# Graph layer: a block's h term kept in PSUM with its bias as a one-row product

**Profile.** The page is one execution under the profiler, slowest core; times in us unless marked ns, Lnnn a source line. Parts: engine busy times, 40 slices in busy tenths (PEclk is TensorE's granted clock), DMA queues, the critical chain, the costliest instruction groups (busy, mean ns, idle before and its releaser), DMA issues.

```text
span 1111.4 us, 21040 instructions
## 1 busy us (share of the span) xinstructions
PE 809.8 (73%) x4997; PEld 630.5 (57%) x4997; DVE 653.9 (59%) x1791; ACT 263.9 (24%) x534; POOL 798.1 (72%) x844
## 2 busy tenths in 40 slices
PE   2058877778777777877877777776677788778796
PEld 1026655556556565655655665565565566556575
DVE  7867755555654655655555555555554456555576
ACT  5853211111111111211111111111111112111126
POOL 6757777777777777777777777777777777777710
PEclk9989989898998988998898898999998889988898
DMA  9966544545555555555454455545555454445415
GB/s 314 355 193 178 168 126 133 153 134 145 147 146 148 144 145 146 146 146 146 118 151 132 143 146 144 147 147 147 144 145 146 145 144 138 126 139 148 139 42 231
DMA packets 106698, 171.59 MB, mean 154 GB/s; under 512 B 17997, under 2 KB 76089, under 8 KB 106585
## 3 DMA queue, kind: packets, MB, share of 16 engines
q0 software_dynamic: 39408, 107.66, 33.6%
q1 hardware_dynamic: 66089, 62.76, 18.1%
q10 hardware_dynamic: 1088, 0.00, 0.1%
HBM read 156.72 MB, written 13.64 MB: 153 GB/s over the span
## 4 chain that ended last, share of the span: by engine, by line
POOL 44%; issue 26%; PE 12%; DMA 10%; ACT 3%; DVE 3%; DVEq 0%; POOLq 0%; ACTq 0%; SPq 0%
POOL ring L612 41%; DMA ring<-h_rows,idx 10%; PE bank L704 5%; PE bank L728 3%; PE bank L721 2%; ACT y_t L916 2%; POOL raw L548 1%; PE bank L714 1%; POOL ring L548 1%; POOL acc L548 1%; PE bank L715 1%; ACT acc L898 1%; DVE acc L1115 1%; DVE early_stats L972 0%; DVE acc L1131 0%
## 5 line engine op out<-in xcount | busy, mean ns | idle before, releaser
L612 POOL DMA_INDIRECT ring<-h_rows,idx x765 | 739.1, 966 | 238.5 <-issue 224.9
L704 PE MATMUL bank<-ring,sel 128*64 128x257 f32 x1556 | 236.9, 424 | 242.5 <-DMA ring<-h_rows,idx 213.3
L1115 DVE TENSOR_TENSOR acc<-acc,bank 128x189 f32 x416 | 145.8, 350 | 301.1 <-PE bank L715 168.6
L704 PEld LDWEIGHTS bank<-ring,sel 128*64 128x64 f32 x1556 | 108.8, 144 | 315.7 <-issue 174.7
L879 ACT ACTIVATE grp<-bank 128x257 f32<-128x257 f32 x208 | 80.3, 386 | 763.7 <-PE bank L715 750.6
L728 PE MATMUL bank<-acc,w 128*128 128x182 f32 (+2 forms) x840 | 159.7, 338 | 0.2 <-ACT acc L906 0.2
L721 PE MATMUL bank<-acc,w 128*128 128x182 f32 (+2 forms) x840 | 157.1, 342 | 0.0
L721 PEld LDWEIGHTS bank<-acc,w 128*128 128x128 f32 x840 | 147.0, 214 | 0.0
L728 PEld LDWEIGHTS bank<-acc,w 128*128 128x128 f32 x840 | 142.4, 208 | 0.5 <-ACT acc L906 0.4
L714 PE MATMUL bank<-ident,grp 128*128 128x128 f32 x416 | 101.9, 331 | 17.5 <-DVE acc L1115 17.5
L714 PEld LDWEIGHTS bank<-ident,grp 128*128 128x128 f32 x416 | 45.5, 153 | 111.7 <-issue 100.3
(11 more groups left out here) (107 smaller groups left out, 579.3 us busy)
## 6 DMA issues: line engine op xcount, KB each, us to landing
acc<-first_sums SPq DMA_DIRECT2D x34, 819.0 KB, 6.6
ring<-h_rows,idx POOLq DMA_INDIRECT x765
raw<-h_rows SPq DMA_DIRECT2D x640, 1.0 KB
thr<-h_rows SPq DMA_DIRECT2D x640, 1.0 KB
xh<-in_x SPq DMA_DIRECT2D x12, 512.0 KB, 10.8
h_rows<-y_t SPq DMA_DIRECT2D x12, 512.0 KB
h_rows_sb<-h_rows SPq DMA_DIRECT2D x33, 182.0 KB
out<-xh SPq DMA_DIRECT2D x11, 512.0 KB
```

The lines of the kernel that those rows point to most:

```text
L612: pool.indirect_dma_start(out=to[:, 0:D], out_offset=None, in_=h_dram, in_offset=bass.IndirectOffsetOnAxis(ap=idx[:, b, q * TILES + t:q * ...
L704: last = pe.matmul(group_ps[q % 2][u * COLS:(u + 1) * COLS, :], sel[:, q % 2, t, :], rows, start=(v == 0), stop=(v == RUN_TILES - 1), tile ...
L1115: dve.tensor_tensor(to, to, turned[:, :, u, 0:SEL].rearrange("p h (v n) -> p v h n", v=SUMS), ALU.add).then_inc(added, 1)
```

**Starting point.**

- median of 3 runs: 1114.06 us (1113.97 to 1115.65)
- profiled execution: 1113.25 us
- its span: 1111.4 us
- busy: PE, PEld, DVE, ACT, POOL: 809.8, 630.5, 653.9, 263.9, 798.1 us
- chain that ended last: POOL 44%, issue 26%, PE 12%, DMA 10%, ACT 3%, DVE 3%
- L612, gathers from h: minimum, median, maximum: 940, 946, 1337 ns
- L1127, L1130, L1131 (three operations of a value), 105 each: 55.0, 55.2, 56.1 us
- L879 (copy of a group) and L898 (shift of the sums), ScalarE: 80.3, 61.3 us

**Computes.**

```
h = relu(layernorm(x))
z2 = concat([h[src], h[dst]], axis=1)                  # E x 512
e  = z2 @ W1 + b1                                      # W1: 512 x 256
deg = seg(1); s = seg(|w|) + 1e-8                      # seg: sum over the edges of a dst node, w = eig[:, 0]
mean_agg = seg(e) / max(deg, 1)
dir_av   = seg(e * |w / s|)
dir_dx   = |seg(e * w / s) - h|
out = concat([h, mean_agg, dir_av, dir_dx]) @ W2 + b2  # W2: 1024 x 256
out = relu(batchnorm(out * snorm) * gamma + beta)
result = x + h + out
```

**Patch.** The block's term W1' h + b1 stays in its PSUM bank: to each half's two products a third is added, the row b1 times a row of ones. ScalarE's two copies with bias are gone, and VectorE reads the term from PSUM. VectorE writes the sum of the term and the product back into the product's bank and no more into SBUF. The third product of a block, which used the bank of the term, now uses that of the first product, and so waits for the first value of the block (val_ready) and not for b_ready. TensorE's wait for hand_ones moves from ahead of the loop to the last group of period 4. b1 is loaded as one row.

```diff
-        b1_t = small[:, 1:3]
-        b_rows = sb("b_rows", [P, HALVES, NB])
+        b1_row = sb("b1_row", [1, D])
...
-        a_ps = [a_ps0, a_ps1, feat_ps]
+        a_ps = [a_ps0, a_ps1, a_ps0]
...
@@ tensor: sum_group
                     pe.wait_ge(gathered[q % RING], from_pool(i, r, q))
+                if known(g, HAND_FIRST * GROUPS - 1):
+                    pe.wait_ge(hand_ones, 2)
...
@@ tensor: product, p == 1
-                    dense(feat_ps, w1, 1, h_blk[:, :, 0:w], w, True, True).then_inc(b_done, 1)
+                    if known(j, 0):
+                        pe.wait_ge(small_loaded, 64)
+                    for ho in range(HALVES):
+                        for h in range(HALVES):
+                            pe.matmul(feat_ps[:, ho, 0:w], w1[:, HALVES + h, ho * P:(ho + 1) * P], h_blk[:, h, 0:w],
+                                      start=(h == 0), stop=False, skip_group_check=True)
+                        last = pe.matmul(feat_ps[:, ho, 0:w], b1_row[0:1, ho * P:(ho + 1) * P], ones[0:1, 0:1].to_broadcast([1, w]),
+                                         start=False, stop=True, skip_group_check=True)
+                    last.then_inc(b_done, 1)
@@ tensor: product, p == 3
-                    pe.wait_ge(b_ready, j + 1)
+                    pe.wait_ge(val_ready, 2 * j + 1)
                     a_product(2)
@@ tensor: ahead of the loop
             pe.wait_ge(grp_consts, 2)
-            pe.wait_ge(hand_ones, 2)
             pe.wait_ge(ring_ones, 1)
@@ scalar: loads
-            for v, to in ((b1, b1_t), (b2, b2_t), (gamma, gamma_t), (beta, beta_t)):
+            act.dma_start(b1_row[:, :], b1.rearrange("(a n) -> a n", a=1)).then_inc(small_loaded, 16)
+            for v, to in ((b2, b2_t), (gamma, gamma_t), (beta, beta_t)):
@@ scalar: part, p == 1
-                    act.wait_ge(b_done, j + 1)
-                    for h in range(HALVES):
-                        last = act.activation(b_rows[:, h, 0:w], feat_ps[:, h, 0:w], ACT.Identity, bias=b1_t[:, h:h + 1])
-                    last.then_inc(b_ready, 1)
@@ vector: value
-                step(j, n, dve.tensor_tensor(spread_b[:, :, 0:w], b_rows[:, :, 0:w],
+                step(j, n, dve.tensor_tensor(spread_b[:, :, 0:w], feat_ps[:, :, 0:w],
                                              spread.unsqueeze(1).to_broadcast([P, HALVES, w]), ALU.mult))
                 dve.wait_ge(a_done, 3 * j + v + 1)
-                step(j, n + 1, dve.tensor_tensor(spread_b[:, :, 0:w], spread_b[:, :, 0:w], a_ps[v][:, :, 0:w], ALU.add))
-                return dve.tensor_tensor(to, spread_b[:, :, 0:w],
+                step(j, n + 1, dve.tensor_tensor(a_ps[v][:, :, 0:w], spread_b[:, :, 0:w], a_ps[v][:, :, 0:w], ALU.add))
+                return dve.tensor_tensor(to, a_ps[v][:, :, 0:w],
                                          inverse_of.unsqueeze(1).to_broadcast([P, HALVES, w]), ALU.mult)
@@ vector: part, p == 2
-                    dve.wait_ge(b_ready, j + 1)
+                    dve.wait_ge(b_done, j + 1)
```

More of the change, by code:

```diff
@@ L256, in build @@
         b_done = sem("b_done")
-        b_ready = sem("b_ready")
         a_done = sem("a_done")
```

**Forecast.** The prediction took GpSimd's successive indirect gathers to bound the kernel. Its terms, -3.5 + 0.8 + 1.3 - 1.5 = -2.9 us, gave 1111.2 us, range 1107.0 to 1114.3.

**After the run.** New time over old: 0.9899, so faster.

The changed kernel takes 1103.95 us (median of 5 runs, 1102.33 to 1104.64) against 1114.55 us for the kernel before in the same runs: 10.6 us less, ratio 0.9899 with an interval of 0.9885 to 0.9912.

What follows compares the result with a forecast made beforehand.

Steps and rivals of the forecast that it cites:

- The operands in PSUM: Gathers in the loop: operands moved from SBUF to PSUM may shorten stretched ones (966 ns against 946 median); 1.5 us off.
- The start: Start of the loop: without the wait for the ones, TensorE begins some 4 us earlier; 3.5 us off.
- TensorE's slack: Between 134 and 1035 us: one-row products (0.35 us a block) and removed ScalarE copies vanish in TensorE's 213.3 us wait.
- The late products: Blocks 0 and 1: products add 0.8 us; end: third product's 1.4 us slip, half hidden, and last products add 1.3.
- The other side: Loop: if TensorE releases the ring in most periods, 34 blocks add 12 us, some 1122 us; slower got 0.11.

**Why the prediction had the direction but missed the size.**

**The main cause.** The change took 10.6 us off (1114.55 to 1103.95 us), nearly all of it through the place of VectorE's operands; an earlier start gave 3.8 us, and TensorE's added work took about 3.0 us back. The kernel is paced by GpSimd's indirect gathers, 0.95 us each and 0.30 us apart. A gather that starts while a VectorE operation with two SBUF operands has been running for some 0.04 us or more is late by the rest of that operation less 0.13 us, up to 0.39 us. Two of the three operations that form each value of a block were of that kind. In the profiled execution before they stretched 52 gathers by 10.4 us in all; after the change each has an operand in PSUM, and stretches none. Put back alone, with the rest of the change and ScalarE's copies in both kernels, the operands in SBUF brought the time from 1102.50 to 1112.63 us, 10.1 us; with only the sums written to PSUM, and read there by the third operation, the kernel before went from 1113.40 to 1109.30 us.

The Trainium skill's page "SBUF — State Buffer", section "Who interferes with whom", says that a VectorE instruction with two SBUF inputs contends with a GpSimd instruction that reads SBUF, and that one with at most one SBUF input, outside the two-port modes, does not. The traces agree: gathers of 1.28 and 1.31 us beside the first kind and of 0.95 us beside the second. The same page of the Trainium skill, section "SBUF: two separate sides", describes the shared ports as an exclusive lock, which whichever starts first holds for its whole instruction. The traces agree that the first one wins: an operation that began 0.01 us after a gather took 0.56 us and not 0.54, and left the gather at 0.95 us. They differ in how long a gather holds: of 0.95 us it cost such an operation at most 0.07 us, and operations that began over 0.03 us after a gather's start took their usual time.

**The operands in PSUM, allowed at 1.5 us.** This is the step that failed. The mechanism was named, but its size was a guess: the mean of 966 ns against a median of 946 ns gives 765 x 20 ns = 15 us of stretch in all, and a tenth of it was allowed, with no reason given. The runs give 10.1 us for this term, and the traces 9.4 us less busy time on those gathers. The timeline before already held the answer: beside each long gather stands an operation that had begun before it, and summing by that operation gives the two that the change moves 10.4 of the 15.4 us.

**The start, -3.5 us.** TensorE was to begin some 4 us earlier without its wait for the ones, and GpSimd's first gather from the stored h with it. Right: with that wait moved and nothing else, TensorE's first sums began at 58.40 us and not at 62.37, that gather at 63.70 us and not at 66.72, and the kernel took 3.8 us less (ratio 0.9967, interval 0.9951 to 0.9982). In the profiled execution of the whole change that gather was only 0.8 us earlier, since the stored h was there 1.9 us later.

**TensorE's slack.** The added products and the copies taken from ScalarE were to vanish in TensorE's wait for gathered rows. Right: that wait fell from 213.3 to 181.4 us, issue time before the gathers stayed at 225 to 226 us, and with the copies kept the kernel took 1102.50 us. The size of the products was wrong: 0.35 us a block were put down, taking the eight records of a part for eight products. They are four products of two records each, so the two one-row products are four records, and the part grew from 1.44 to 2.63 us, by 1.2 us.

**The late products, +0.8 us at the start and +1.3 us at the end.** The first were the products of the first two blocks, where TensorE is busy; at the end the third product was forecast to slip 1.4 us behind the first value, half of it hidden. In the last period it waited 1.34 us. From the last gather's end to the end of the span it is 0.7 us more than before in the profiled executions (49.4 against 48.7 us), so more of it was hidden than the forecast had. Taken together these costs are not far from the forecast: with the one-row products and the new wait beside the moved wait for the ones, operands left in SBUF, the kernel took 1112.63 us, and with that moved wait alone 1109.59 us, 3.0 us apart against 2.1 us forecast. The runs of these two kernels spread over 8.6 and 4.4 us, so the 3.0 us are rough, and how they divide into the products, the wait and chance differences in which gathers are hit was not separated.

**The other side, 12 us more if TensorE set the pace.** The forecast allowed that TensorE, and not GpSimd, releases the places for gathered rows in most periods, so that its added products would lengthen the loop. It did not come: GpSimd's gathers waited for TensorE 13.8 us in 32 places after the change, against 16.9 us in 29 before.

The runs form a chain from the kernel before to the change with ScalarE's copies kept: -3.8 us for the start, +3.0 us for TensorE's added work and wait, -10.1 us for the operands. That these add up to the whole, -10.9 us, holds by construction and proves nothing more; the change without the copies measured -10.6 us in its own runs.

**What to carry to other kernels.**

When a stream of GpSimd gathers sets the pace, compare its mean with its median, and where they differ look up what VectorE was doing at the start of each long one: the total excess, summed by operation, estimates the price of that operation's second SBUF operand (10.4 us by the trace here, 10.1 us by the runs). Leaving an intermediate in the PSUM bank where it was produced can pay though neither VectorE nor ScalarE is near its limit and the moved operations get no faster. And count how many records of the profile one product leaves before costing more products by its records.

**What the runs showed of the hardware.**

Whichever of a gather and a VectorE operation with two SBUF operands starts first makes the other wait. An operation that has run for some 0.04 us holds a gather up nearly to its own end (1.31 us for 0.95). A gather holds an operation up too, but only by 0.01 to 0.07 us at its very start: in the trace before, an operation that began at 501.66 us, 0.01 us after a gather, took 0.56 us and not 0.54, and one that began 0.04 us before a gather took 0.61 us, both gathers staying at 0.95 us. Beside an operation with one operand in PSUM no gather was late, though it may write to SBUF: 19 of 19 gathers that began over 0.2 us before the end of a value's second operation before the change, and 74 of 74 beside its three operations after it, took 0.96 us at most.

A product over one row is not cheaper than a full one: in the last period of the changed kernel its two records, of 182 columns, took 0.51 and 0.50 us up to what followed, where the four records of the two full products beside them took 0.81 us.
